# Queries-ahead columns and half of the last two runs in one 512-column group, in an eight-core macaron layer

### What is the reference?

```python
def reference(x, w_q, w_k, w_v, w_o, W_r, W_k, W_v, mu_r, mu_k):   # x: 1 x 2048 x 128, f32
    x = x + 0.5 * ffn(layernorm(x), W_r, W_k, W_v, mu_r, mu_k)
    x = x + attn(layernorm(x), w_q, w_k, w_v, w_o)
    x = x + 0.5 * ffn(layernorm(x), W_r, W_k, W_v, mu_r, mu_k)
    return x

def attn(x, w_q, w_k, w_v, w_o):              # H, D = 16, 64
    q, k, v = (einsum('ntc,hdc->nhtd', x, w) for w in (w_q, w_k, w_v))
    a = einsum('nhtd,nhsd->nhts', q, k) / 8
    a = softmax(where(t < s, -inf, a))        # causal over the tokens
    return einsum('nhts,nhsd->nthd', a, v).reshape(n, t, -1) @ w_o

def ffn(x, W_r, W_k, W_v, mu_r, mu_k):        # x_prev: x of the token before
    xr, xk = mu_r * x + (1 - mu_r) * x_prev, mu_k * x + (1 - mu_k) * x_prev
    return sigmoid(xr @ W_r.T) * (square(relu(xk @ W_k.T)) @ W_v.T)
```

### What was edited?

The group of the queries ahead and its interleaving with the last runs go. One group of 512 columns holds the 256 columns of the queries ahead, then the lower half of the heads of run 15 and of run 14. It is followed by a group of runs 12 and 13 with all heads (512 columns) and one of runs 14 and 15 with the upper half of the heads (256 columns). The queries ahead lose their bank and their own form of the weighted sum, and VectorE's step that added their two sums; the queries of these runs are laid out anew, so that the copies of the second half of the query step come in more parts. All five programs have a new order; two more blocks of filler matmuls stand ahead of the first transpose, and none is left at the end. The transfers from outside and the split of the normalisations between the engines stay.

```diff
-Z_EXT_BANK = 7
...
-EXT = "ext"
 HH = H // 2
-
-
+JOINED = "joined"
 GROUPS = [(r, r + 2, 0, H) for r in range(0, NB - 4, 2)]
-GROUPS += [EXT, (NB - 4, NB, 0, HH), (NB - 4, NB, HH, H)]
-EXT_AT = GROUPS.index(EXT)
+GROUPS += [JOINED, (NB - 4, NB - 2, 0, H), (NB - 2, NB, HH, H)]
+JOINED_AT = GROUPS.index(JOINED)
+BASE = {JOINED: (NB - 2) * RUN, (NB - 2, NB, HH, H): NB * RUN}
+COLUMNS = NB * RUN + 2 * HH * OWN
+EDGES = H + RUN
+
+
+def group_base(g):
+    return BASE.get(g, g[0] * RUN)
 
 
...
 def group_units(m):
 
-    r0, r1 = group_runs(GROUPS[m])
-    w = run_width(GROUPS[m])
-    return [(m, j, max(0, j - r0) * w, w if j >= r0 else 0) for j in range(r1)]
-
-
-UNITS = []
-for place, group in enumerate(GROUPS):
-    if place == EXT_AT + 1:
-        UNITS += [unit for pair in zip(group_units(EXT_AT), group_units(place)) for unit in pair]
-    elif group != EXT:
-        UNITS += group_units(place)
-UNITS_EDGE = [sum(edge > 0 for _, _, _, edge in UNITS[:n + 1]) for n in range(len(UNITS))]
+    g = GROUPS[m]
+    if g == JOINED:
+        half = HH * OWN
+        units = [(m, j, j * H, GC, [(j * H, (j + 1) * H, 0)]) for j in range(NB - 2)]
+        units.append((m, NB - 2, (NB - 2) * H, GC, [((NB - 2) * H, (NB - 1) * H, 0), (GC - half, GC, H)]))
+        units.append((m, NB - 1, (NB - 1) * H, GC - half, [((NB - 1) * H, GC - half, 0)]))
+        return units
+    r0, r1 = g[:2]
+    w = (g[3] - g[2]) * OWN
+    return [(m, j, max(0, j - r0) * w, (r1 - r0) * w, [((j - r0) * w, (j - r0 + 1) * w, H)] if j >= r0 else [])
+            for j in range(r1)]
+
+
+UNITS = [unit for m in range(len(GROUPS)) for unit in group_units(m)]
+UNITS_EDGE = [sum(len(edges) > 0 for _, _, _, _, edges in UNITS[:n + 1]) for n in range(len(UNITS))]
...
 def group_tiles(g):
 
-    if g == EXT:
-        return [(h, (h + 1) * HR * TB, h * HR * TB) for h in range(2)]
+    if g == JOINED:
+        return [(0, HR * TB, 0), (1, NB * TB, HR * TB), (2, NB * TB, NB * TB - OWN), (3, (NB - 1) * TB, (NB - 1) * TB - OWN)]
     runs = [r for r in range(*g[:2]) for _ in range(g[2], g[3], HH)]
     return [(n, (r + 1) * TB, r * TB + LEAD) for n, r in enumerate(runs)]
 
+
+def ahead(m, tile):
+
+    return GROUPS[m] == JOINED and tile < 2
...
-Q_USES = [(b0, b1, range(h, min(H, h + CH // (OE * (b1 - b0))))) for b0, b1 in Q_BLOCKS
-          for h in range(0, H, CH // (OE * (b1 - b0)))]
+Q_HEADS = [range(0, 3), range(3, 6), range(6, 8), range(8, 11), range(11, 14), range(14, 16)]
+Q_USES = [(b0, b1, heads) for b0, b1 in Q_BLOCKS for heads in Q_HEADS]
...
 PROGRAMS = {
     "pe": """
-        warm T1 K R T1 V K R V T1 G G T2 warm T1 T2 K Q Q Q Q warm Q Q warm piece piece R piece piece piece
-        V piece warm piece R K piece piece row V row scores scores piece piece M scores piece piece scores
...
-        scores av oproj scores scores av scores oproj av av av av av av oproj oproj oproj oproj T1 warm K R
-        warm T1 V K R V
+        warm warm warm warm T1 warm R K warm T1 V R K G T1 V warm T1 T2 R K G T2 V Q R Q Q Q Q Q T2 piece
+        piece K piece piece piece V piece row M piece piece scores M piece piece scores row piece piece T2
...
+        scores av av scores scores av scores av scores av oproj av av av av oproj oproj oproj T1 oproj K V R
+        T1 K R V
     """,
...
-        row row own own row row own own row row row row out out
+        row own own row row row own own row row row row out out
...
+        def at_columns(m, off, end):
+
+            base = group_base(GROUPS[m])
+            return slice(base + off, base + end)
 
-        def q_parts(main, ext, n):
+        def q_parts(main, n):
 
             b0, b1, heads = Q_USES[n]
+            nh = len(heads)
             hs = slice(heads[0], heads[-1] + 1)
-            bank = ps[:, q_bank(n), 0:len(heads) * (b1 - b0) * OE].rearrange(
-                "c (h r p) -> c h r p", h=len(heads), p=OE)
-            to = main[:, b0 * RUN:b1 * RUN].rearrange("c (r h p) -> c h r p", h=H, p=OWN)[:, hs, :, :]
-            to_ext = ext[:, b0 * H:b1 * H].rearrange("c (r h) -> c h r", h=H)[:, hs, :]
-            return (to, bank[:, :, :, 1:]), (to_ext, bank[:, :, :, 0])
+            bank = ps[:, q_bank(n), 0:nh * (b1 - b0) * OE].rearrange("c (h r p) -> c h r p", h=nh, p=OE)
+            whole = min(b1, NB - 2)
+            rows = main[:, b0 * RUN:whole * RUN].rearrange("c (r h p) -> c h r p", h=H, p=OWN)[:, hs, :, :]
+            parts = [(rows, bank[:, :, 0:whole - b0, 1:])]
+            if b1 == NB and heads[0] < HH:
+                for place, r in enumerate((NB - 1, NB - 2)):
+                    at = group_base(JOINED) + (place + 2) * HH * OWN
+                    last = main[:, at:at + HH * OWN].rearrange("c (h p) -> c h p", p=OWN)[:, hs, :]
+                    parts.append((last, bank[:, :, r - b0, 1:]))
+            elif b1 == NB:
+                last = main[:, NB * RUN:COLUMNS].rearrange("c (r h p) -> c h r p", h=HH, p=OWN)
+                parts.append((last[:, heads[0] - HH:heads[-1] + 1 - HH, :, :], bank[:, :, NB - 2 - b0:, 1:]))
+            base = group_base(JOINED)
+            ext = main[:, base + b0 * H:base + b1 * H].rearrange("c (r h) -> c h r", h=H)[:, hs, :]
+            return parts + [(ext, bank[:, :, :, 0])]
 
         def mx_bank(step):
 
...
-                    m, j, off, _ = UNITS[n]
+                    m, j, off, end, _ = UNITS[n]
                     bank = take(n % NS, s_ex, n + 1)
                     if n == FIRST[m]:
                         if m == 0:
...
                         else:
                             pe.wait_ge(d_row[m], 16)
                     pe.wait_ge(s_lo, keys_job(j) + 1)
-                    width = group_width(GROUPS[m])
-                    high, low = [part[:, off // run_width(GROUPS[m]):, :] for part in columns(m)]
-                    to = by_run(bank[:, off:width], m)
+                    at = at_columns(m, off, end)
                     keys = slice(j * TB, (j + 1) * TB)
-                    pe.matmul(to, xh[:, keys], high, start=True, stop=False)
-                    pe.matmul(to, xl[:, keys], high, start=False, stop=False)
-                    pe.matmul(to, xh[:, keys], low, start=False, stop=True).then_inc(s_sc, 1)
+                    pe.matmul(bank[:, off:end], xh[:, keys], qh[:, at], start=True, stop=False)
+                    pe.matmul(bank[:, off:end], xl[:, keys], qh[:, at], start=False, stop=False)
+                    pe.matmul(bank[:, off:end], xh[:, keys], ql[:, at], start=False, stop=True).then_inc(s_sc, 1)
                 elif step == "av":
 
-                    m, j, off, _ = UNITS[n]
+                    m, j, off, end, _ = UNITS[n]
                     if n == FIRST[m]:
-                        take(z_bank(m), *sums_done(m))
+                        take(Z_BANK, s_z, m + 1)
                     pe.wait_ge(s_vl, keys_job(j) + 1)
                     pe.wait_ge(s_ex, n + 1)
-                    width = group_width(GROUPS[m])
-                    to = ps[:, z_bank(m), off:width]
-                    if GROUPS[m] == EXT:
-
-                        pe.wait_ge(s_pd, n + 1)
-                        pe.wait_ge(s_pp, n + 1)
-                        both = ps[:, z_bank(m), :].rearrange("c (two q) -> c two q", two=2)[:, :, off:width]
-                        pe.matmul(both, vh[:, j, :], p_parts[:, :, n % NP, off:width], start=n == FIRST[m], stop=False)
-                        pe.matmul(to, vl[:, j, :], ph[:, n % NP, off:width], start=False, stop=n == LAST[m])\
-                            .then_inc(s_av, 1)
-                        continue
-                    pe.matmul(to, vh[:, j, :], ph[:, n % NP, off:width], start=n == FIRST[m], stop=False)
-                    pe.matmul(to, vl[:, j, :], ph[:, n % NP, off:width], start=False, stop=False)
+                    to = ps[:, Z_BANK, off:end]
+                    pe.matmul(to, vh[:, j, :], ph[:, n % NP, off:end], start=n == FIRST[m], stop=False)
+                    pe.matmul(to, vl[:, j, :], ph[:, n % NP, off:end], start=False, stop=False)
                     pe.wait_ge(s_pd, n + 1)
                     pe.wait_ge(s_pp, n + 1)
-                    pe.matmul(to, vh[:, j, :], pl[:, n % NP, off:width], start=False, stop=n == LAST[m])\
+                    pe.matmul(to, vh[:, j, :], pl[:, n % NP, off:end], start=False, stop=n == LAST[m])\
                         .then_inc(s_av, 1)
...
-                    if g == EXT:
-
+                    if g == JOINED:
+
+                        act.wait_ge(s_mask, 2)
                         act.activation(ze[:, :, :].rearrange("c h r -> c r h"),
-                                       ps[:, z_bank(n), NB * H:2 * NB * H].rearrange("c (r h) -> c r h", h=H), ACT.Copy)\
-                            .then_inc(s_z_low, 1)
+                                       ps[:, Z_BANK, 0:NB * H].rearrange("c (r h) -> c r h", h=H), ACT.Copy)
+                        for place, r in enumerate((NB - 1, NB - 2)):
+                            at = (place + 2) * HH * OWN
```

(117 more changed lines are left out.)

72 lines of the change are left out of this document (25 added, 47 removed).

### What did one profiled run look like?

The page is one execution under the profiler, slowest core; times in us unless marked ns, Lnnn a source line. Parts: engine busy times, 40 slices in busy tenths (PEclk is TensorE's granted clock), DMA queues, the critical chain, the costliest instruction groups (busy, mean ns, idle before and its releaser), DMA issues.

```text
span 209.3 us, 3920 instructions; the slowest of 8 cores (205.5 to 209.3 us)
## 1 busy us (share of the span) xinstructions
PE 189.1 (90%) x1037; PEld 148.1 (71%) x1037; DVE 161.8 (77%) x479; ACT 121.4 (58%) x290; POOL 82.5 (39%) x141
## 2 busy tenths in 40 slices
PE   7555976888969999999999999999999999999993
PEld 2244765565648888888877868888888887768952
DVE  1237588689999999999999898987678556579762
ACT  3308586614758766848635936586676693943322
POOL 2228566310651314433353463244433553622510
PEclk9995899999999999999999999999999999999999
DMA  4890000000000000000000000000000000000001
GB/s 90 156 354 39 0 5 2 0 2 3 0 2 12 5 0 0 3 7 10 0 4 0 0 0 0 5 0 2 3 0 0 4 0 2 2 3 0 0 0 28
DMA packets 2208, 3.88 MB, mean 19 GB/s; under 512 B 734, under 2 KB 1420, under 8 KB 1932
## 3 DMA queue, kind: packets, MB, share of 16 engines
q1 hardware_dynamic: 2188, 3.63, 6.6%
HBM read 3.35 MB, written 0.13 MB: 17 GB/s over the span
## 4 chain that ended last, share of the span: by engine, by line
PE 65%; DVE 17%; issue 7%; DMA 5%; POOL 2%; ACT 1%; SPq 1%; POOLq 0%; DVEq 0%; ACTq 0%
PE ps L604 7%; PE ps L605 7%; PE ps L606 7%; PE ps L578 7%; PE ps L625 7%; PE ps L626 6%; PE ps L629 6%; DMA xk<-x_slab 5%; PE ps L643 4%; PE ps L566 4%; DVE most L877 4%; DVE p_parts L907 2%; DVE ps L874 2%; PE ps L520 2%; DVE bn L790 2%
## 5 line engine op out<-in xcount | busy, mean ns | idle before, releaser
L1018 POOL TENSOR_TENSOR p_parts<-prob,p_parts 128x192 fp32r<-128x192 f32 (+16 forms) x90 | 53.4, 599 | 82.8 <-ACT p_parts L751 82.3
L750 ACT ACTIVATE prob<-ps 128x512 f32<-128x512 f32 (+16 forms) x90 | 46.8, 520 | 42.4 <-DVE ps L895 11.4
L877 DVE TENSOR_REDUCE most<-ps 128x1 f32<-128x512 f32 (+3 forms) x86 | 51.0, 611 | 3.1 <-PE ps L578 1.5
L907 DVE TENSOR_TENSOR p_parts<-prob,p_parts 128x320 fp32r<-128x320 f32 (+16 forms) x90 | 44.2, 516 | 7.8 <-ACT p_parts L751 7.7
L751 ACT ACTIVATE p_parts<-ps 128x512 fp32r<-128x512 f32 (+16 forms) x90 | 46.6, 518 | 0.0
L604 PE MATMUL ps<-qh,xh 128*128 128x512 f32 (+1 forms) x74 | 29.5, 399 | 0.0
L625 PE MATMUL ps<-p_parts,vh 128*128 128x512 f32 (+1 forms) x74 | 29.5, 398 | 0.0
L626 PE MATMUL ps<-p_parts,vl 128*128 128x512 f32 (+1 forms) x74 | 28.1, 379 | 0.0
L629 PE MATMUL ps<-p_parts,vh 128*128 128x512 f32 (+1 forms) x74 | 27.9, 377 | 0.0
L606 PE MATMUL ps<-ql,xh 128*128 128x512 f32 (+1 forms) x74 | 27.8, 376 | 0.0
L605 PE MATMUL ps<-qh,xl 128*128 128x512 f32 (+1 forms) x74 | 27.8, 376 | 0.0
(11 more groups left out here) (135 smaller groups left out, 311.5 us busy)
## 6 DMA issues: line engine op xcount, KB each, us to landing
xk<-x_slab SPq DMA_DIRECT2D x4, 256.0 KB, 9.7
wqk<-w_qk SPq DMA_DIRECT2D x1, 1024.0 KB, 10.8
wvo<-w_vo SPq DMA_DIRECT2D x1, 1024.0 KB, 11.6
xo<-xk SPq DMA_DIRECT2D x16, 8.0 KB
wf<-w_ffn SPq DMA_DIRECT2D x1, 192.0 KB, 4.0
y<-xo SPq DMA_DIRECT2D x2, 64.0 KB, 2.0
qh<-mrow SPq DMA_DIRECT2D x7, 2.0 KB
xe<-xk SPq DMA_DIRECT2D x4, 2.0 KB
```

The costliest lines, as they stand in the source:

```text
L750: act.activation(prob[whole], bank, ACT.Exp, scale=SCALE)
L877: dve.tensor_reduce(most[:, m % 2, tile, part:part + 1], ps[:, mx_bank((step, n)), 0:keys], AX.X, ALU.max).then_inc(s_rd, 1)
L907: dve.tensor_tensor(pl[tile], prob[whole], ph[tile].bitcast(F32), ALU.subtract).then_inc(s_pd, 1)
L1018: pool.tensor_tensor(pl[tile], prob[whole], ph[tile].bitcast(F32), ALU.subtract).then_inc(s_pp, 1)
```

### What were the times without the change?

| | before |
|---|---|
| time of three runs, median (lowest to highest) | 211.38 us (211.36 to 212.28) |
| profiled execution: span of its slowest core, core 5 | 209.3 us |
| its other cores | 205.5 to 208.8 us |
| busy: TensorE (PE) | 189.1 us, 90%, 1037 matmuls |
| busy: VectorE (DVE) | 161.8 us, 77% |
| busy: ScalarE (ACT) | 121.4 us, 58% |
| busy: GpSimd (POOL) | 82.5 us, 39% |
| chain that ended last | PE 65%, DVE 17%, issue 7%, DMA 5% |

### What did the forecast say?

VectorE was taken to set the pace in the middle, TensorE's issue in the attention's last third. From 211.4 us, 3.1 us of issue was subtracted, other costs roughly offsetting, giving 208.2 us, range 203.8 to 212.2.

### What happened to the run time?

New time over old: 0.9452, so faster.

The kernel takes 200.19 us (median; 200.13 to 200.23) against 211.83 us before in the same session (first measured 211.38): 0.9452 of the time before, 95% interval 0.9424 to 0.9479, so 5.5% faster, 11.6 us. The median before counts one disturbed execution of four (225.4 us; the others 211.36 to 212.28); the ratios, and all times of the experiments, leave disturbed executions out.

A forecast was written before the change was run, and what follows sets the result against it.

The forecast's parts named there:

- The regrouping saves about 3 us of TensorE issue: Last third of the attention, TensorE gapless: fewer narrow matmuls paid at a floor cut issue from 49.6 to 46.5 us, saving 3.1.
- The new order … should pay for the rest: Pieces spread further towards the end, where VectorE has room, were to offset what remained of the extra copies' cost.
- The nine more copies and subtractions, "some 2 us where VectorE is full": Second half of the queries: nine more ScalarE copies and nine more VectorE subtractions, costing some 2 us where VectorE is full.
- The tail within 0.5 us: End of the kernel: the tail loses its filler matmuls but stays as long within 0.5 us.
- The other side, TensorE waiting for VectorE in the middle for 5 us: Strongest contrary case: new order leaves TensorE waiting in the middle for 5 us, kernel takes 213; chance of slower 0.18.

### Why was the prediction wrong?

It forecast faster, 208.2 us (203.8 to 212.2), and the kernel took 200.19: the direction holds, the size is out of the range. The measured 11.6 us have two causes of about the same size. One is the new order of all engines up to the 46th piece (a piece is a matmul and a maximum over up to 512 keys), which the forecast took for neutral: with the old groups kept, exchanging only this order gave 205.7 us for 211.7, and exchanging it back in the new kernel gave 206.0 for 200.2, so about 6 us. The other is the regrouping with the order behind it, 5.4 us on every core, of which the forecast had 3.1.

**The regrouping saves about 3 us of TensorE issue: right.** From the 46th piece on, the distances behind all score and sum matmuls add up to 79.1 us with the old groups, under the old order and the new one, and to 75.3 us in the kernel after: 3.8 us less. TensorE's idle time in that stretch fell by 1.0 us, so part of the 3.8 can be waiting. Cutting only the joined group's scores back into narrow and 256-column matmuls cost 2.4 us, against 3.6 expected from 0.11 us a narrow matmul; the first of a narrow group gives way after 0.07. By the Trainium skill ("TensorE: Matmul & The Clock Gate", section "LDWEIGHTS (loading the stationary operand)") a load takes the columns of the weight divided by 1.2 in ns, an estimate of 107 ns for 128; the traces agree with 0.11 us between starts, though their records show a load as 0.19 us long, overlapped.

**"The new order … should pay for the rest": the step that failed.** The forecast let the order pay for about 0.5 us of extra copies and gave it no term of its own. It was worth about 6 us up to the 46th piece, and its sources stood in the profile before. (A small slip beside it: 211.4 less 3.1 is 208.3, not 208.2.)

- The middle, 2.6 to 2.9 us. The prediction read VectorE busy for 19.09 of 20 us and took from it only that extra copies would hurt. It is a pace that an order can change: from the first unit of scores to the 46th piece before needed 46.2 us (51.55 to 97.75), after 43.3 (48.67 to 92.01), with the same units, pieces and sums; with the old groups and the new order up to that piece 43.6 (48.98 to 92.61). TensorE's idle time in it fell from 2.3 to 0.7 us. The largest part of the 2.3 is one wait of 1.93 us (at 59.9 to 61.9 us) for the small operation of VectorE that negates the maxima and stood behind three low parts; it is there in every core with the old order and in none with the new. That this wait alone makes the difference was not run. A smaller part is that low parts of VectorE run beside GpSimd's half of a unit: up to the 46th piece, in old groups, the new order had them at 9.9 instead of 11.7 us, and moving seven low parts one or two pieces later in the new kernel gave back 1.6 us.
- The start, 2.6 to 2.9 us. The prediction looked at the attention alone, and the slowest core had lost 2.9 us by its second transpose (18.05 against 15.13 us on a core not held), because one 0.13 us operation stood in VectorE's queue behind statistics that waited for a slab. In the new kernel that place is worth 5.0 us (205.23 for 200.19 with it put back): 3.7 us of later transpose and 1.6 us that follow it where the granted clock fell to 0.66 (20 to 25 us). In the old kernel moving it alone gave nothing clear of noise (0.9975, 0.9928 to 1.0021): the slowest core reached its first unit 2.2 us sooner and lost 1.3 of it again from there to the 46th piece, with the clock at 0.66 from 60 to 65 us, while two cores held by slabs as late, whose clock stayed at 1.00 there, kept 1.9 us at that piece.
- The clock, which the prediction did not name. Every core of the kernel before spent a stretch between 10 and 33 us at 1.2 GHz, two of them another near 60 us; with the new order up to the 46th piece, more fillers among it, no core did until the end of the kernel. How much of the 6 us belongs to the fillers was not run apart.

**What lies behind the 46th piece** is 5.4 us on every core (98.6 to 93.2), 1.6 more than the score and sum matmuls account for; 1.4 of that are distances behind the pieces (10.8 to 9.4 us for 41 of them). With the new order up to that piece and the old one behind it TensorE still had gaps from 92 to 110 us (17.47 of 18, VectorE 17.63); after, none. How much of this belongs to the new order of pieces and how much to the groups, which let later pieces wait, was not run apart.

**The nine more copies and subtractions, "some 2 us where VectorE is full": oversized.** VectorE's subtractions of the query step took 8.3 us before and about 9.3 after, and VectorE's total fell by 8.1 us.

**The tail within 0.5 us: right.** From the last sum to the end the slowest cores took 12.9 us before, 13.2 after; over the eight cores it is 12.9 to 13.3 before and 12.2 to 13.2 after.

**The other side, TensorE waiting for VectorE in the middle for 5 us,** named the right lever with the wrong sign: such waits were in the kernel before, 2.3 us of them in the middle, and 0.7 after.

### What carries over to other kernels?

When a change brings a new order of everything, cut both traces at moments where the same work is done, and give the order a term of its own: here it was worth as much as the regrouping. An operation that only feeds another engine belongs ahead of anything in its queue that waits for a transfer, and the slowest of eight cores shows whether it is. Before saying that an engine gives back a gain, compare the granted clock of the same stretch on all cores: here the cores that kept the clock kept the gain. And measure such a step in the kernel that it will live in, since the same move was worth nothing clear of noise in one and 5.0 us in the other.

### What did the runs show of the hardware?

- VectorE's 128x4 operation with two inputs took 0.13 us by itself and 1.42 to 1.85 us beside GpSimd's 1,024-column product of 1.89 us. The Trainium skill ("GPSIMD Engine Reference", section "1. Specifications") says that GpSimd's interfaces to the on-chip buffer are shared with VectorE and contended by its operations with two inputs from there; the traces agree, and show that a tiny operation can be held for nearly the length of the long one.
- On 9 of 24 cores with the old order up to the 46th piece (the kernel before, the one with the moved offsets, the new groups with the old order) the granted clock fell to 1.2 GHz near the one wait of 1.93 us between 54 and 62 us. TensorE had been busy for 3.08 of the 5 us from 55 to 60 us on one of them and then had 0.66 from 60 to 65 us. From the first unit to the 46th piece, a fall cost 1.2 to 1.3 us (47.5 for 46.2 in old groups, 47.8 to 47.9 for 46.6 to 46.7 in new ones).
- Without filler matmuls the granted clock was 0.59 over the last 8.4 us, mostly the lower level of 1.2 GHz, after TensorE had been busy for 4.00 of 4.80 us; before it was 1.00 over the last 8.4 us with 14 fillers. The tail of the slowest core grew by 0.3 us.
- The same third slab was first used between 11.5 and 15.0 us on the eight cores of one execution, and the spans of the kernel before spread by 3.8 us, of the one after by 1.9.
